# Recommender kernel on one core: eight of 208 embedding rows per sample move from Pool's gathers to single-row DMAs on SP and ACT

**Profiler page.** The page is one execution under the profiler, slowest core; times in us unless marked ns, Lnnn a source line. Parts: engine busy times, 40 slices in busy tenths (PEclk is TensorE's granted clock), DMA queues, the critical chain, the costliest instruction groups (busy, mean ns, idle before and its releaser), DMA issues.

```text
span 4274.2 us, 27895 instructions
## 1 busy us (share of the span) xinstructions
PE 2085.2 (49%) x9803; PEld 1759.2 (41%) x9803; DVE 570.0 (13%) x768; ACT 277.3 (6%) x671; POOL 3148.3 (74%) x3334
## 2 busy tenths in 40 slices
PE   0111299113971149711595116941279312896619
PEld 0101187102861138501484105831168201776619
DVE  0011011011111011111111101111112101121201
ACT  0000011000110001100011000100011000111101
POOL 7777777777777777777777777777777777777770
PEclk9555599556995569855798558975589655998859
DMA  4112145122452124421344213432145221455524
GB/s 155 27 27 58 28 154 187 28 58 59 140 169 59 26 71 129 169 59 26 94 124 150 59 26 124 142 103 59 26 127 161 82 58 27 139 183 187 207 58 161
DMA packets 233877, 419.67 MB, mean 98 GB/s; under 512 B 59444, under 2 KB 89477, under 8 KB 233733
## 3 DMA queue, kind: packets, MB, share of 16 engines
q1 hardware_dynamic: 127072, 308.42, 19.5%
q0 software_dynamic: 106496, 109.26, 13.0%
q10 hardware_dynamic: 164, 0.05, 0.0%
HBM read 417.50 MB, written 0.01 MB: 98 GB/s over the span
## 4 chain that ended last, share of the span: by engine, by line
POOL 61%; issue 20%; PE 18%; DMA 1%; POOLq 0%; DVE 0%; ACT 0%; DVEq 0%
POOL rows L185 61%; PE sums L328 17%; PE first_sum L295 1%; DMA rows<-in_emb_table,idx_b 0%; DVE pooled L210 0%; POOLq L181 0%; DMA rows<-in_emb_table,idx_a 0%; PE first_sum L343 0%; POOLq L183 0%; PE turned L275 0%; DMA idx_a<-in_r_x 0%; ACT feat L393 0%; POOLq L100 0%; POOLq L190 0%; DVE presum L233 0%
## 5 line engine op out<-in xcount | busy, mean ns | idle before, releaser
L185 POOL DMA_INDIRECT rows<-in_emb_table,idx_a x1792 | 1695.0, 946 | 548.7 <-issue 545.6
L185 POOL DMA_INDIRECT rows<-in_emb_table,idx_b x1536 | 1452.6, 946 | 468.4 <-issue 467.8
L275 PE MATMUL turned<-ident,pooled 128*128 128x128 f32 x208 | 64.7, 406 | 2164.4 <-DVE pooled L210 2121.9
L275 PEld LDWEIGHTS turned<-ident,pooled 128*128 128x128 f32 x208 | 31.2, 189 | 2196.7 <-DVE pooled L210 2149.1
L328 PE MATMUL sums<-hidden,weights 128*128 128x256 f32 (+1 forms) x4680 | 930.3, 358 | 0.0
L328 PEld LDWEIGHTS sums<-hidden,weights 128*128 128x128 f32 x4680 | 804.1, 190 | 125.6 <-issue 34.6
L210 DVE TENSOR_REDUCE pooled<-rows 128x64 f32<-128x512 f32 x416 | 420.7, 1018 | 2430.3 <-DMA rows<-in_emb_table,idx_b 1679.0
L328 PE MATMUL sums<-feat,weights 128*128 128x256 f32 (+1 forms) x2808 | 544.0, 356 | 0.0
L295 PE MATMUL first_sum<-feat,weights 128*128 128x256 f32 (+1 forms) x1872 | 525.9, 452 | 12.2 <-ACT feat L393 12.2
L328 PEld LDWEIGHTS sums<-feat,weights 128*128 128x128 f32 x2808 | 485.0, 190 | 56.4
L295 PEld LDWEIGHTS first_sum<-feat,weights 128*128 128x128 f32 x1872 | 432.3, 256 | 89.5 <-issue 11.2
(11 more groups left out here) (8 smaller groups left out, 1.3 us busy)
## 6 DMA issues: line engine op xcount, KB each, us to landing
weights<-in_w SPq DMA_DIRECT2D x27, 3584.0 KB
weights<-in_w SPq DMA_DIRECT2D x27, 3072.0 KB
weights<-in_w SPq DMA_DIRECT2D x18, 3328.0 KB
weights<-in_w SPq DMA_DIRECT2D x18, 1664.0 KB
rows<-in_emb_table,idx_a POOLq DMA_INDIRECT x1792, 2.5
rows<-in_emb_table,idx_b POOLq DMA_INDIRECT x1536, 2.4
weights<-in_w SPq DMA_DIRECT2D x9, 1792.0 KB
weights<-in_w SPq DMA_DIRECT2D x9, 1536.0 KB
```

Source lines behind the costliest of these rows:

```text
L185: pool.indirect_dma_start(out=rows[:, s, b * DIM:(b + 1) * DIM], out_offset=None, in_=table, in_offset=bass.IndirectOffsetOnAxis(ap=idx[:, ...
L275: last = nc.tensor.transpose(turned[:, k % 2, u * P:(u + 1) * P], pooled[:, k, u, :], ident[:, :])
```

**Starting point.**

| | before |
|---|---|
| time, median of 3 | 4268.25 us (4267.5 to 4268.43) |
| span of the profiled execution | 4274.2 us |
| busy: PE | 2085.2 us (49%) |
| busy: Pool | 3148.3 us (74%) |
| busy: VectorE (DVE) | 570.0 us (13%) |
| busy: ScalarE (ACT) | 277.3 us (6%) |
| mean granted clock of TensorE | 0.749 of full speed |
| DMA traffic | 419.67 MB, mean 98 GB/s |
| chain that ended last | POOL 61%, issue 20%, PE 18%, DMA 1% |

**Reference program.**

```python
# r_x: 2048 samples x 26 fields x 8 indices into a table of 125000 x 64 float32
pooled = emb_table[x].sum(axis=2)              # bag of 8 rows summed
feat = pooled.reshape(x.shape[0], -1)          # 26 * 64 = 1664
for w1, b1, w2, b2 in three_blocks:            # hidden widths 1024, 1024, 512
    h = relu(feat @ w1 + b1)
    feat = relu(h @ w2 + b2 + feat)
return sigmoid(feat @ lin_w + lin_b)
```

**Modification.** Of the last two fields of each sample (the last chunk), bag positions 0 to 3 are no longer gathered by Pool but fetched row by row: field 0 of the chunk by SP, field 1 by ACT, one 256-byte DMA for each row. The indices of these rows are loaded at the start for the whole batch and shifted left by 8 on VectorE to byte offsets; 32 (wide) or 16 (narrow) offsets are loaded into registers at a time, and each DMA reads the table at its register's offset. Pool gathers the other 200 of 208 rows of each sample. The last chunk gets buffers of its own (`shared`), the others have 12 instead of 13. ScalarE's copies, relus and bias adds of all passes but the last move to VectorE, which first pools all fields of a pass and then copies its chunks; the presum buffer is gone, the sum is made in PSUM. SP's weight pieces of the pass before are issued between the bands of row DMAs: a band is the 32 or 16 rows of one register load, 32 bands a pass. ScalarE still does the sigmoid, and it helps VectorE in the last pass.

```diff
+    LENT = (4, 4)
+    LAST = CHUNKS - 1
+    OWN = FIELDS - FPC
-    SLOTS = 13
+    SLOTS = 12
+    QUARTERS = 4
+    BANDS = P // QUARTERS
+    BASE = SLOTS + WIDE * FPC
...
+        def rows_at(engine, f, p, units, q):
+            each = QUARTERS * LENT[f]
+            start = units_before(p, units) * each
+            _, vals = nc.values_load_multi_w_load_instructions(
+                lent_at[f][q:q + 1, bass.ds(start, units * each)], engines=[engine],
+                min_val=0, max_val=(VOCAB - 1) * ROW_BYTES,
+                skip_runtime_bounds_check_because="every index names a row of the table")
+            return vals
+        def lent_home(u, f, j, q, b):
+            s = j * BANDS + q
+            return shared[s:s + 1, u, f, b * DIM:(b + 1) * DIM].bitcast(U8)
+        def row_of(at):
+            return table_bytes[bass.ds(at, ROW_BYTES)].rearrange("(a c) -> a c", a=1)
...
@@ Pool, gather @@
+                    if g == LAST:
+                        pool.wait_ge(fields_pooled, BASE + fields_before(p, units))
+                        pool.sem_inc(fields_begun, 1)
+                        for b in range(LENT[f], BAG):
+                            column(shared[:, u, f, :], b, idx, u, col + b).then_inc(pool_landed[u][f], 16)
+                    else:
+                        freed = n - SLOTS + 1 if n >= SLOTS else n - SLOTS + 1 - FPC
+                        if n < SLOTS and units == WIDE:
+                            freed = n - SLOTS + 1 - WIDE * FPC
+                        pool.wait_ge(fields_pooled, fields_before(p, units) + (BASE + freed))
+                        pool.sem_inc(fields_begun, 1)
+                        for b in range(BAG):
+                            column(rows[:, n % SLOTS, :], b, idx, u, col + b).then_inc(rows_landed[n % SLOTS], 16)
...
@@ VectorE, pool_fields @@
+                        if LENT[f] < BAG:
+                            dve.wait_ge(pool_landed[u][f], (p + 1) * ((BAG - LENT[f]) * 16))
+                        for q in range(QUARTERS):
+                            lent_landed = (sp_landed, act_landed)[f][u][q]
+                            dve.wait_ge(lent_landed, (p + 1) * (LENT[f] * BANDS * 16))
+                        source = shared[:, u, f, :]
+                    else:
+                        dve.wait_ge(rows_landed[n % SLOTS],
+                                    rows_before(p, units) + (n // SLOTS + 1) * BAG * 16)
+                        source = rows[:, n % SLOTS, :]
...
@@ VectorE, one_pass @@
+                helped = after is None
                 pool_fields(p, units, early, units * FIELDS)
                 N = units * P
+                for k in range(0 if helped else CHUNKS):
+                    dve.wait_ge(chunks_turned, p * CHUNKS + (CHUNKS + k + 1))
+                    nc.vector.tensor_copy(feat[:, k, 0:N], turned[:, k % 2, 0:N]).then_inc(feat_copied, 1)
...
+                for i in range(2 * BLOCKS):
+                    blk, down = i // 2, i % 2
+                    for m in range(COLS[i]):
+                        if down:
+                            n = blk * CHUNKS + m
+                            total = sums[:, (OUT0[i] + m) % 2, 0:N]
+                            col = VEC0[BLOCKS + blk] + m
+                            dve.wait_ge(feat_summed, p * RES + (n + 1))
+                            nc.vector.scalar_tensor_tensor(
+                                out=total, in0=total, scalar=vecs[:, col:col + 1], in1=feat[:, m, 0:N],
+                                op0=ALU.add, op1=ALU.add).then_inc(residual_added, 1)
+                            if not helped:
+                                dve.wait_ge(residual_added, p * RES + (n + 1))
+                                nc.vector.tensor_scalar_max(feat[:, m, 0:N], total, 0.0).then_inc(feat_ready, 1)
+                        elif not helped:
+                            total = sums[:, (OUT0[i] + m) % 2, 0:N] if i else first_sum[:, m, 0:N]
+                            col = VEC0[blk] + m
+                            dve.wait_ge(hidden_summed, p * HID + (HID0[blk] + m + 1))
+                            nc.vector.tensor_scalar(
+                                out=hidden[:, m, 0:N], in0=total, scalar1=vecs[:, col:col + 1],
+                                scalar2=0.0, op0=ALU.add, op1=ALU.max).then_inc(hidden_ready, 1)
+                        if i:
+                            blocks += ROWS[i]
...
+                if not helped:
+                    dve.wait_ge(logit_summed, p + 1)
+                    dve.wait_ge(prob_ready, p + 1)
+                    nc.vector.tensor_copy(logits[:, 0:N], first_sum[0:1, 0, 0:N]).then_inc(logits_copied, 1)
...
+            def place_rows(u0, u1):
+                for f in range(FPC):
+                    each = QUARTERS * LENT[f]
+                    nc.vector.tensor_single_scalar(
+                        lent_at[f][:, u0 * each:u1 * each], lent_idx[f][:, u0 * each:u1 * each],
+                        ROW_SHIFT, op=ALU.logical_shift_left).then_inc(lent_at_ready, 1)
+            dve.wait_ge(first_lent_loaded, FPC * 16)
+            place_rows(0, WIDE)
+            dve.wait_ge(other_lent_loaded, FPC * 16)
+            place_rows(WIDE, UNITS)
...
@@ PE, later_matrix @@
-                    own, own_before, done = residual_added, p * RES + blk * CHUNKS, feat_summed
+                    own, own_before, done = feat_ready, p * RES + blk * CHUNKS, feat_summed
...
@@ ACT @@
+            def fetch(p, units):
+                act.wait_ge(fields_pooled, BASE + fields_before(p, units))
+                act.sem_inc(act_fetch_begun, 1)
+                for q in range(BANDS):
+                    at = rows_at(ACT_ENGINE, 1, p, units, q)
+                    for n, (u, j, b) in enumerate(product(range(units), range(QUARTERS), range(LENT[1]))):
+                        act.dma_start(lent_home(u, 1, j, q, b), row_of(at[n])).then_inc(act_landed[u][j], 16)
...
+            def help_last(p):
...
+            fetch(0, WIDE)
+            act.wait_ge(vec_rows_loaded, VEC_DMAS * 16)
+            act.wait_ge(lent_at_ready, 2 * FPC)
+            with act.Fori(1, WIDE_PASSES) as p:
+                fetch(p, WIDE)
+                finish(p - 1, WIDE)
+            fetch(WIDE_PASSES, 1)
+            finish(WIDE_PASSES - 1, WIDE)
+            assert NARROW_PASSES == 2
+            fetch(PASSES - 1, 1)
+            finish(PASSES - 2, 1)
+            help_last(PASSES - 1)
+            finish(PASSES - 1, 1)
...
@@ SP @@
+            def next_piece(p, j, more):
+                if j + WSLOTS < PIECE_COUNT or more:
+                    piece_used(p, j)
+                    load_piece((j + WSLOTS) % PIECE_COUNT)
+            def fetch(p, units, q):
+                at = rows_at(SP_ENGINE, 0, p, units, q)
+                for n, (u, j, b) in enumerate(product(range(units), range(QUARTERS), range(LENT[0]))):
+                    sp.dma_start(lent_home(u, 0, j, q, b), row_of(at[n])).then_inc(sp_landed[u][j], 16)
+            def stage(p, units, after, after_units, before, pieces, bands):
+                sp.wait_ge(fields_pooled, BASE + fields_before(p, units))
+                sp.sem_inc(sp_fetch_begun, 1)
+                loaded = 0
+                for q in range(BANDS):
+                    fetch(p, units, q)
+                    while loaded < min(pieces, pieces * (q + 1) // bands):
+                        if before is None:
+                            load_piece(loaded)
+                        else:
+                            next_piece(before, loaded, True)
+                        loaded += 1
+                    if q == BANDS * 3 // 4 and after is not None:
+                        sp.wait_ge(fields_pooled, fields_before(p, units) + (BASE + IDX_HALF * units * FPC))
+                        load_idx(after, after_units, 0)
+                assert loaded == pieces
                 if after is not None:
-                    sp.wait_ge(fields_pooled,
-                               fields_before(p, units) + (SLOTS + IDX_HALF * units * FPC))
-                    load_idx(after, after_units, 0)
-                for j in range(PIECE_COUNT):
-                    if j == 1 and after is not None:
-                        sp.wait_ge(fields_pooled, fields_before(p, units) + (SLOTS + units * FIELDS))
-                        load_idx(after, after_units, 1)
-                    if j + WSLOTS < PIECE_COUNT or after is not None:
-                        piece_used(p, j)
-                        load_piece((j + WSLOTS) % PIECE_COUNT)
+                    sp.wait_ge(fields_pooled, fields_before(p, units) + (BASE + units * FIELDS))
+                    load_idx(after, after_units, 1)
...
+            stage(0, WIDE, 1, WIDE, None, WSLOTS, BANDS * 3 // 4)
+            sp.wait_ge(lent_at_ready, 2 * FPC)
+            with sp.Fori(1, WIDE_PASSES - 1) as p:
+                stage(p, WIDE, p + 1, WIDE, p - 1, PIECE_COUNT, BANDS * 3 // 4)
```

(139 more changed lines are left out.)

**Estimate beforehand.** The prediction took Pool, with 3,328 gathers at 1.25 us each, to bound the kernel before. It summed 4,268 - 160 (gathers removed) + 50 (given back at the end) to about 4,160 us, range 4,100 to 4,420.

**Outcome.** The edit saved 2.8% of the run time.

| | before | after |
|---|---|---|
| time, median | 4268.3 us | 4146.9 us (4146.44 to 4147.27) |
| ratio to before | 1 | 0.9715 [0.9702, 0.9729] |
| span of the profiled execution | 4274.2 us | 4145.0 us |
| busy: Pool / VectorE / ScalarE | 3148.3 / 570.0 / 277.3 us | 3020.2 / 810.9 / 33.4 us |
| mean granted clock of TensorE | 0.749 | 0.797 |

A forecast was written before the change was run, and what follows sets the result against it.

The forecast's parts named there:

- This step: On Pool, the change takes 128 gathers away at 1.25 us each, 160 us less.
- Whether SP and ACT keep up: In a wide pass, 1,024 row DMAs per queue at 0.40 to 0.45 us take 410 to 460 of about 500 us.
- the strongest objection: On SP or ACT a row costs 0.55 us, a wide pass lasts 563 us, kernel near 4,650 us; slower given 0.31.
- The give-back: At the end, a narrow pass gathers for only 250 us while PE needs that or more; 50 us charged.
- the forecast's delay of PE: On PE, twelve first-matrix chunks of 5.7 us each move behind the last field, 69 us more before the later matrices.

**Why the time came out near the forecast.**

**The main cause.** Pool's gathers set the pace of every pass before, at 1.25 us each. The change takes 128 of 3,328 away. With that part alone, eight of 208 rows of each sample left unfetched and out of the sums, the kernel took 4108.9 us instead of 4268.2 us: 159 us, where 128 x 1.25 = 160 was forecast. This step was right.

**Whether SP and ACT keep up.** The forecast was 0.40 to 0.45 us for a row, worked out from one DMA issue of 0.31 us and one of 0.38 us, and hence 410 to 460 us of a 500 us pass. ACT took 0.405 us a row and 415 us; SP, with the weight pieces in between, 476 us, or 0.465 us a row, a little above the range. Both fit into a wide pass, and narrowly, as was said: with a fifth row on ACT the queue became the bound, a wide pass took 536 us instead of 499, and the kernel 4457.9 us (one execution). That is the way in which the strongest objection, a row price of 0.55 us, would have shown. Its 4,650 us is not added up in the forecast, and lies above the forecast's own range. That the price came out is in part luck: the DMA instruction itself took 0.22 us, less than the two issues it was taken from, and what comes between two rows made up for it.

**The give-back.** The forecast took 50 us off the gain; 38.8 us were given back (4146.9 us against 4108.1 us for the change without any row DMA). So the forecast came out 13 us too high, 11 of them from this term, the rest from rounding. That its size was near is luck in good part, for it stood on another path. It put the cost on VectorE, which now copies chunks only after all fields of a pass are pooled, and on PE, which starts the later matrices later and at the pace of the weights would need longer than a narrow pass. The change without its row DMAs keeps that order and takes 4108.1 us, no more than the Pool part alone: by itself the order costs nothing. With the rows, PE had finished the last wide pass and stood idle for 29 us before it could begin the first narrow one.

In its place stands SP. The sum held SP against a wide pass only and forgot that a narrow pass halves Pool's work and SP's rows, but not the twelve weight pieces that SP issues between them; and rows end a pass only when they have landed. With SP's rows of the two narrow passes given back to Pool, the kernel took 4121.0 us: 26 us less, although Pool had eight gathers more (10 us). So these rows cost 36 us of the 38.8; ACT's rows, 214 and 215 us of issue in the same passes, cost little.

Why SP is late is read from the trace alone, and the two narrow passes differ. In the first, some 18 us are lost, and SP waited 26.6 us for PE to be done with weight buffers while rows stood behind those pieces; the chain that ended last runs through PE up to 3,688.7 us and only then through SP. Here the forecast's delay of PE does take part. PE reached the later matrices of the last wide pass 51 us after its first product behind the last field (3,503.2 to 3,554.0 us), where the kernel before took 6 us (3,649.6 to 3,655.3). The forecast had 69 us for the twelve chunks and let them act on PE's own time; they acted, as far as the trace shows, through SP's queue. SP issued its rows there from 3,504.5 to 3,762.3 us; these 258 us less the 26.6 would be 231 us, by this estimate inside Pool's 250. SP's rows with the old order of VectorE, or ahead of the weight pieces, were not tried, so the share of the order in the 36 us stays open.

In the second narrow pass SP waited for PE for only 3.1 us, and still needed 262 us for its 512 rows, where Pool needed 250 us for its gathers and ACT 215 us for as many rows. Durations of the row DMAs of the last narrow pass, first SP's, then ACT's (count, ns min/median/max):

```profile
L525 SPq DMA_DIRECT2D shared<-in_emb_table x512: 227/228/5348, 3773.5 to 4035.0; - x171
```

```profile
L442 ACTq DMA_DIRECT2D shared<-in_emb_table x512: 222/222/521, 3773.1 to 3987.7; - x171
```

The median is the same, but single issues on SP last up to 5.3 us. Between the weight pieces, groups of 32 rows took 11.6 to 19.1 us; the excess of the twelve groups over 11.6 us adds up to 41 us of the 47 us between SP and ACT. On this the Trainium skill, page "DMA: Bandwidth & Descriptors", section "Queues, rings and completion order", says that SP and ACT each own one ring on each of the same 16 DMA engines, and that an engine consumes a ring in order. The trace agrees as far as it goes: rows on the queue that also carries the weights are held up, by up to 5.3 us, and rows on the other are not, 0.52 us at most. It does not show the rings, and moving the weights to another queue was not tried, so what holds up these issues stays open too.

**What to carry to other kernels.**

When work moves from the engine that sets the pace to others, hold each new queue against the shortest stage that it serves, with everything that stays constant there, here weight loads that do not shrink with the pass, and with every wait for another engine that stands between the new instructions. A price for a small DMA can be bounded by single issues in the trace before, with an estimate for its register load, and the share that one may move is then the pace divided by the price; one row more for one of the two queues cost 311 us here. To find where a gain went, compare when the old bound ends with when the kernel ends: Pool ended 166 us sooner, the profiled span was 129 us shorter (4,274.2 to 4,145.0 us), and only the 37 us behind Pool had to be explained.

**What the runs showed of the hardware.**

- A 256-byte DMA at a register's offset cost ACT's queue 0.405 us in a wide pass, of which 0.22 us is the DMA instruction; rows follow each other at 0.31 us on ACT and 0.32 us on SP. Most of the rest is register loads: on ACT 32 offsets took 2.2 us, 20 took 1.5 us and 16 took 1.3 us, so a row gets dearer with a shorter load (0.070, 0.075 and 0.084 us of it; 0.405, 0.413 and 0.420 us for a row in all).
- 16,384 such DMAs beside Pool's gathers did not slow them: 944 ns each with them, 944 ns in the change without them and 946 ns in the kernel before.
- On the queue with the large weight transfers the same small DMA now and then took up to 5.3 us to issue, and the last one of the first narrow pass 7.6 us to land. On the other queue no issue of the last narrow pass took over 0.52 us.
